# Own-side keys of a batch: rotate each tile, then normalise it by itself, in pieces spread over three units

**Profiler page.** The page is one execution under the profiler, slowest core; times in us unless marked ns, Lnnn a source line. Parts: engine busy times, 40 slices in busy tenths (PEclk is TensorE's granted clock), DMA queues, the critical chain, the costliest instruction groups (busy, mean ns, idle before and its releaser), DMA issues.

```text
span 868.5 us, 12007 instructions
## 1 busy us (share of the span) xinstructions
PE 743.7 (86%) x3761; PEld 584.0 (67%) x3764; DVE 605.3 (70%) x1128; ACT 415.8 (48%) x817; POOL 311.1 (36%) x356
## 2 busy tenths in 40 slices
PE   2704647379999999899998999989999999999997
PEld 2502333367776778667776687767888888888886
DVE  4896962666696676966779688777666666666665
ACT  1203324257665667557675566544434434434332
POOL 3054201655595565945579366630000000000000
PEclk9865868699999999999999999999999999999999
DMA  7413000000000000000000100012433233343321
GB/s 261 156 48 97 2 0 24 1 0 2 0 1 1 13 0 0 0 12 0 0 0 0 37 1 1 6 36 75 140 128 118 94 127 115 97 127 111 100 91 49
DMA packets 25117, 44.90 MB, mean 52 GB/s; under 512 B 2752, under 2 KB 9728, under 8 KB 24832
## 3 DMA queue, kind: packets, MB, share of 16 engines
q1 hardware_dynamic: 23552, 43.98, 15.6%
q10 hardware_dynamic: 1536, 0.56, 0.2%
HBM read 43.35 MB, written 1.18 MB: 51 GB/s over the span
## 4 chain that ended last, share of the span: by engine, by line
PE 66%; DVE 21%; issue 5%; ACT 4%; DMA 2%; SPq 1%; POOL 1%; DVEq 0%; ACTq 0%
PE ps L788 13%; PE ps L790 13%; PE ps L789 13%; PE ps L940 4%; PE ps L942 3%; PE ps L941 3%; PE ps L1002 3%; PE ps L1014 3%; DVE nmx L1410 3%; PE ps L1072 3%; DVE paT_lo L1320 2%; PE ps L1048 2%; DMA w2f<-in_w2T 1%; DVE qf L1487 1%; DVE XN L1202 1%
## 5 line engine op out<-in xcount | busy, mean ns | idle before, releaser
L788 PE MATMUL ps<-lnT_hi,W_hi 128*128 128x512 f32 x272 | 106.0, 390 | 0.0
L790 PE MATMUL ps<-lnT_hi,W_lo 128*128 128x512 f32 x272 | 105.8, 389 | 0.0
L789 PE MATMUL ps<-lnT_lo,W_hi 128*128 128x512 f32 x272 | 105.8, 389 | 0.0
L524 POOL TENSOR_TENSOR pa<-pa,rin 128x384 f32<-128x384 f32 (+1 forms) x64 | 62.6, 978 | 119.3 <-DVE rin L1428 119.2
L732 ACT ACTIVATE aT_hi<-aT 128x512 fp32r<-128x512 f32 x68 | 43.0, 632 | 109.3 <-DVE aT L1353 109.3
L619 ACT ACTIVATE paT_hi<-ps 128x512 fp32r<-128x512 f32 x112 | 62.8, 597 | 67.7 <-PE ps L1072 67.5
L625 ACT ACTIVATE pa<-ps,nbq,qsc 128x384 f32<-128x384 f32 (+1 forms) x128 | 91.9, 730 | 5.3 <-DVE nbq L1417 5.3
L1320 DVE TENSOR_TENSOR paT_lo<-ps,paT_hi 128x512 fp32r<-128x512 f32 x112 | 73.3, 679 | 17.1 <-ACT paT_hi L619 17.0
L1320 DVE TENSOR_TENSOR aT_lo<-aT,aT_hi 128x512 fp32r<-128x512 f32 x68 | 47.1, 693 | 47.2 <-ACT aT_hi L732 47.2
L1596 DVE TENSOR_TENSOR hT<-hT,cb 128x512 f32<-128x512 f32 x64 | 44.2, 691 | 41.1 <-ACT hT L726 38.2
L1410 DVE TENSOR_REDUCE nmx<-ps 128x2 f32<-128x768 f32 (+1 forms) x64 | 69.2, 1082 | 1.9 <-PE ps L1063 1.9
(11 more groups left out here) (239 smaller groups left out, 1864.3 us busy)
## 6 DMA issues: line engine op xcount, KB each, us to landing
cb<-c_rows SPq DMA_DIRECT2D x64, 256.0 KB, 3.5
kst<-in_experts SPq DMA_DIRECT2D x34, 384.0 KB, 3.0
stag<-in_wq SPq DMA_DIRECT2D x2, 1024.0 KB, 8.4
stag<-in_wo SPq DMA_DIRECT2D x2, 1024.0 KB, 5.5
X<-in_x SPq DMA_DIRECT2D x4, 256.0 KB, 4.8
ctxT<-in_ctxT_in SPq DMA_DIRECT2D x1, 1024.0 KB, 12.5
ctx_sb<-in_ctx_in SPq DMA_DIRECT2D x1, 1024.0 KB, 15.4
ctB<-in_ctxT_in SPq DMA_DIRECT2D x4, 256.0 KB, 2.5
```

Source lines behind the costliest of these rows:

```text
L524: nc.gpsimd.tensor_tensor(pa[:, s, i, 0:n], pa[:, s, i, 0:n], rin[:, s, i:i + 1].to_broadcast([P, n]), ALU.mult).then_inc(pn_done, 1)
L788: mm(out, lhs[0], rhs[0], start=start, stop=False)
L789: mm(out, lhs[0], rhs[1], start=False, stop=False)
L790: return mm(out, lhs[1], rhs[0], start=False, stop=stop)
```

**Old kernel.**

| what | us |
|---|---|
| median of three runs | 872.11 |
| profiled execution, its own time | 870.35 |
| span of the profile | 868.5 |
| TensorE matmul busy | 743.7 (86%) |
| VectorE busy | 605.3 (70%) |
| ScalarE busy | 415.8 (48%) |
| GpSimd busy | 311.1 (36%) |
| chain that ended last: TensorE, VectorE | 66%, 21% |

**Task.**

```python
def rms_norm(x, w, eps=EPS):
    var = jnp.mean(jnp.square(x), axis=-1, keepdims=True)
    return x * jax.lax.rsqrt(var + eps) * w
def rotate_half(x):
    x1, x2 = jnp.split(x, 2, axis=-1)
    return jnp.concatenate([-x2, x1], axis=-1)
q = rms_norm((x @ wq).reshape(B, L, 16, 128), q_norm_w)
k = rms_norm((x @ wk).reshape(B, L, 4, 128), k_norm_w)
v = (x @ wv).reshape(B, L, 4, 128)
k_ctx = rms_norm((h_ctx_kv @ wk_ctx).reshape(B, T, 4, 128), k_norm_w)
v_ctx = (h_ctx_kv @ wv_ctx).reshape(B, T, 4, 128)
q = q * cos + rotate_half(q) * sin
k = k * cos + rotate_half(k) * sin
k_full = jnp.concatenate([k_ctx, k], axis=1)       # 512 keys for 256 queries
v_full = jnp.concatenate([v_ctx, v], axis=1)
k_full, v_full = (jnp.repeat(a, 4, axis=2) for a in (k_full, v_full))
scores = jnp.einsum('blhd,bmhd->bhlm', q, k_full) * scale + mask
out = jnp.einsum('bhlm,bmhd->blhd', softmax(scores), v_full).reshape(B, L, 2048) @ wo
```

**Modification.** Scaling a row of a head commutes with the rotation. So the own-side tiles are rotated raw and multiplied by `krs` at the end, tile by tile, with four functions in place of two. For tile 2, the crossed product (two half-width operations) and the product with the cosines move to unit 4, the sum and the scaling to unit 5; for tile 3, crossed product and cosines move to unit 5, sum and scaling stand in unit 6. One slot of `kt2` serves both tiles. The counts of the semaphores follow, and TensorE's key transposes wait for two scalings per batch. In the batch before the loop (`not old`) all pieces stand together, in the place where the two whole functions stood.

```diff
@@ -1017,7 +1017,7 @@
 
                 def turn_keys(lo, hi):
                     if lo == 0:
-                        pe.wait_ge(kf_own, bn + 1)
+                        pe.wait_ge(kf_own, 2 * bn + 2)
                         pe.wait_ge(kf_ctx, bn + 1)
                     for g in range(lo, hi):
                         if old or g >= 2:
@@ -1441,31 +1441,33 @@
                     v.wait_ge(k_sq, 4 * bn + i + 1)
                     nc.vector.tensor_reduce(kss[:, i, :], heads(ksq), AX.X, ALU.add).then_inc(k_ssq, 1)
 
-                def norm_keys():
-
+                def turn_half(i):
+                    v.wait_ge(k_moved, 4 * bn + i + 1)
+                    if old or i == 3:
+                        v.wait_ge(kn_done, 2 * bn + i - 2)
+                    k, k2 = heads(kst[:, i, :]), heads(kt2[:, 1, :])
+                    nc.vector.tensor_tensor(k2[:, :, 0:h], k[:, :, h:DH], bc(SW[:, 1, i - 2, 0:h], NG, h), ALU.mult)
+                    nc.vector.tensor_tensor(k2[:, :, h:DH], k[:, :, 0:h], bc(SW[:, 1, i - 2, h:DH], NG, h), ALU.mult).then_inc(kr_done, 1)
+
+                def by_cos(i):
+                    v.wait_ge(kr_done, 4 * bn + 2 * i - 3)
+                    k = heads(kst[:, i, :])
+                    nc.vector.tensor_tensor(k, k, bc(CW[:, 1, i - 2, :], NG), ALU.mult).then_inc(kr_done, 1)
+
+                def add_turned(i):
+                    v.wait_ge(kr_done, 4 * bn + 2 * i - 2)
+                    nc.vector.tensor_tensor(kst[:, i, :], kst[:, i, :], kt2[:, 1, :], ALU.add).then_inc(kn_done, 1)
+
+                def norm_key(i):
                     v.wait_ge(krs_ready, bn + 1)
-                    v.wait_ge(k_moved, 4 * bn + 4)
-                    k4 = kst[:, 2:4, :].rearrange("p c (g d) -> p (c g) d", d=DH)
-                    nc.vector.tensor_tensor(k4, k4, krs[:, 2 * NG:4 * NG].unsqueeze(2).to_broadcast([P, 2 * NG, DH]),
-                                            ALU.mult).then_inc(kn_done, 1)
-                    v.wait_ge(kn_done, bn + 1)
-                    for t in range(2):
-                        k, k2 = heads(kst[:, 2 + t, :]), heads(kt2[:, t, :])
-                        nc.vector.tensor_tensor(k2[:, :, 0:h], k[:, :, h:DH], bc(SW[:, 1, t, 0:h], NG, h), ALU.mult)
-                        last = nc.vector.tensor_tensor(k2[:, :, h:DH], k[:, :, 0:h], bc(SW[:, 1, t, h:DH], NG, h), ALU.mult)
-                    last.then_inc(kr_done, 1)
+                    v.wait_ge(kn_done, 2 * bn + i - 1)
+                    k = heads(kst[:, i, :])
+                    nc.vector.tensor_tensor(k, k, krs[:, i * NG:(i + 1) * NG].unsqueeze(2).to_broadcast([P, NG, DH]), ALU.mult).then_inc(kf_own, 1)
 
                 def value_rests():
                     for i in range(4):
                         v.wait_ge(v_hi, 4 * bn + i + 1)
                         rest(cut(V, every, i), ps[:, 6 + i % 2, :]).then_inc(v_lo, 1)
-
-                def rope_keys():
-                    v.wait_ge(kr_done, 2 * bn + 1)
-                    k = kst[:, 2:4, :].rearrange("p c (g d) -> p c g d", d=DH)
-                    nc.vector.tensor_tensor(k, k, CW[:, 1, :, :].unsqueeze(2).to_broadcast([P, 2, NG, DH]), ALU.mult).then_inc(kr_done, 1)
-                    v.wait_ge(kr_done, 2 * bn + 2)
-                    nc.vector.tensor_tensor(kst[:, 2:4, :], kst[:, 2:4, :], kt2[:, :, :], ALU.add).then_inc(kf_own, 1)
 
                 def keys_rest(lo, hi):
                     for g in range(lo, hi):
@@ -1536,8 +1538,14 @@
                         shift(j + 1, 1)
                     if j == UB - 2 and new:
                         if not old:
-                            norm_keys()
-                        rope_keys()
+                            for i in (2, 3):
+                                turn_half(i)
+                                by_cos(i)
+                                add_turned(i)
+                            norm_key(2)
+                        else:
+                            add_turned(3)
+                        norm_key(3)
                     if old and keys(j) == 4:
                         probs(j, 3)
                     if ending and 3 <= j <= 5:
@@ -1547,14 +1555,17 @@
                         rest(cut(QT, every, j % 2), ps[:, 6, :]).then_inc(qT_lo, 1)
                     if s1:
                         sums(j + 1, 0)
-                    if j == UB - 3 and old and new:
-                        norm_keys()
                     if j == UB - 2 and old and new:
                         keys_rest(0, 2)
                     if s1:
                         sums(j + 1, 1)
                     if ending:
                         extra(j, 0)
+                    if j == UB - 4 and old and new:
+                        turn_half(2)
+                    if j == UB - 3 and old and new:
+                        add_turned(2)
+                        turn_half(3)
                     if old:
                         v.wait_ge(oT_hi, u + 1)
                         rest(cut(OT, every), ps[:, 7, :]).then_inc(oT_lo, 1)
@@ -1562,6 +1573,11 @@
                         extra(j, 1)
                     if old and new and 1 <= j <= 4:
                         key_sum(j - 1)
+                    if j == UB - 4 and old and new:
+                        by_cos(2)
+                    if j == UB - 3 and old and new:
+                        norm_key(2)
+                        by_cos(3)
                     if j == UB - 3 and not old:
                         for i in range(4):
                             key_sum(i)
```

**Estimate beforehand.** TensorE, nearly full until its key transposes wait for VectorE, bounds the middle batches. Gains of 3.6 to 5.7 us, less 0.2 per batch, net 3.0 to 5.1, plus about 1 from clock: 867 us, range 863.5 to 871.5.

**Outcome.** Change in run time: -0.46%.

The changed kernel takes 867.85 us, the median of five runs (866.32 to 869.34), against 872.11 us before: a ratio of 0.9954 with a 95% interval of 0.9934 to 0.9973, that is 2.4 to 5.8 us less. The profiled execution took 866.32 us with a span of 864.5 us, where before it was 870.35 and 868.5.

A forecast was written before the change was run, and what follows sets the result against it.

The forecast's parts named there:

- The wait lies on the path: Seventh unit, three middle batches: TensorE's key transposes wait 6.1 us in total for VectorE's last key operation, setting the end.
- That GpSimd, which ended at 260.03, is not what ends the wait: Seventh unit: GpSimd's context-key work ends at 260.03, VectorE's last key operations at 262.45, so GpSimd does not end the wait.
- Tail shorter by 1.2 us: Before the key transposes, one tile's addition and scaling, about 1.25 us, replace two whole-tile operations: 1.2 us less per batch.
- That the 3.4 us of key work in the sixth unit become four pieces of about 2.7 us, with up to 0.7 us more gained on the way: Sixth unit: shorter key work lets the second reciprocal and attention output's remainder go earlier, gaining up to 0.7 us per batch.
- The charge of 0.2 us in the sixth unit: Fifth unit's pieces overflow by 0.4 us and delay the sixth unit's maxima; TensorE waits little there: 0.2 us lost per batch.
- About 1 us from TensorE's clock: In the middle batches, the shorter stop keeps TensorE's clock up: about 1 us more, beyond the net 3.0 to 5.1 us.
- the larger chance: Chances given for the whole kernel: 0.58 faster, 0.36 within half a per cent, 0.06 slower.
- The way to the other side, 874 us by collisions with GpSimd: GpSimd stretches the fifth unit's pieces, the sixth starts 1.2 us late, GpSimd's end still holds the keys: 874 us.

**Why the prediction was nearly right, and which steps missed.**

**The main cause, outright.** A batch is worked in eight units, and in the seventh TensorE transposes the keys of the next batch. In both kernels these transposes wait for VectorE's last key operations, and those start when GpSimd has ended its 2.72 us multiplication of the context keys. GpSimd's next instruction marks that end, before and then after:

```profile
364.15 1.26 POOL L514 TENSOR_TENSOR qve<-qss,numbers 128x4 f32<-128x4 f32 x1
...
362.19 0.72 POOL L514 TENSOR_TENSOR qve<-qss,numbers 128x4 f32<-128x4 f32 x1
```

From there to the transposes it was 2.59 us before the change and is 1.52 us after it (364.15 to 366.74, and 362.19 to 363.71): 1.07 us less, because two operations of one tile stand there in place of two on both tiles. GpSimd itself ends 0.22 us later than before, counted from its first scaling of probabilities in the fifth unit. The difference, 0.85 us, is the gain in the start of the transposes, and the period of a batch shows nearly the same, 0.87 us (103.47 to 102.60). Over three batches that is 2.6 of the 4.3 us by which the median time fell.

**The wait lies on the path: right.** TensorE's wait for the keys fell from 6.1 to 2.8 us in three batches, and the time fell with it.

**That GpSimd, which ended at 260.03, is not what ends the wait: the wrong reading.** It does not end the wait, but it starts the work that does. A product of 128x2 elements stands ahead of the key operations, took 1.35 us and ended with GpSimd's operation in both kernels. With GpSimd's multiplication left out of the changed kernel, that product took 0.14 us, TensorE did not wait for the keys at all, and the period fell by a further 1.25 us.

The Trainium skill, "SBUF — State Buffer", section "Who interferes with whom", says that a VectorE instruction with two inputs in SBUF contends with a GpSimd instruction that reads SBUF, that this contention is an exclusive lock, and that the order of issue decides which of the two blocks. The trace agrees for the multiplication of the context keys: 1.35 us against 0.14 us, the end within 0.05 us of GpSimd's, while a remainder of the transposed probabilities, which reads PSUM, lay inside the same operation of the changed kernel (at 257.69) and took 0.68 us. For a narrow operation it does not agree: beside GpSimd's 2.91 us operation on 128x16 elements (from 243.67 in the changed kernel) two VectorE operations with two inputs in SBUF took 0.69 and 0.68 us (at 243.75 and 244.36), no longer than elsewhere.

**Tail shorter by 1.2 us: right, measured 1.07.**

**That the 3.4 us of key work in the sixth unit become four pieces of about 2.7 us, with up to 0.7 us more gained on the way: this step failed.** The pieces in the sixth unit took 3.62 us (1.90 and 1.72 around the attention output's remainder), because beside GpSimd's scalings of probabilities some of them stretched: 0.93 us for a half-tile product whose other half took 0.41, 1.19 us for a scaling that takes 0.69 in the seventh unit. The maxima of the seventh unit start 0.7 us later than before, not earlier, and TensorE's wait there for the transposed probabilities grew from 0.17 to 0.87 us; the wait for the transposed queries shrank from 1.40 to 0.70 us in turn. The credit of up to 0.7 us became a loss of 0.22 us, by which GpSimd ends later, and the gain per batch came out below the forecast range.

**The charge of 0.2 us in the sixth unit: right.** TensorE's wait there went from 0.27 to 0.44 us.

**About 1 us from TensorE's clock: 0.73 us came, in the first of the three batches alone; that the shorter stop brought it is not shown.** There the granted clock was 0.68 of full speed in the 3.5 us after the 2.02 us stop, between the levels of 1.2 and 2.4 GHz; after the 0.93 us stop it was 1.00. From the transposes to the value tiles it took 13.82 us before and 13.09 us after. But in the second and third batch a stop of 2.0 us left the clock at full speed, and with tile 3's product with the cosines back in the seventh unit stops of 1.7 us did so in all three.

**The sum.** Predicted were 1.0 to 1.7 us per batch net, and 0.87 came. The profiled spans differ by 4.0 us: three times 0.87, 0.73 of clock, and 0.7 that lies outside the middle batches (0.22 ahead of the changed code, 0.36 in the batch before the loop, 0.08 behind the attention). Neither the 0.22 nor the 0.36 is a gain of the change: for the second stretch two kernels with the same code there took 1.5 us longer than the changed kernel did (54.2 against 52.7 us). So 867.0 us came close to 867.85 in part by luck: the gain per batch was smaller than was summed, and some 1.4 us of the spans' difference lies in the clock of one batch and outside the middle batches; the ratio 0.9954 lies just inside the half per cent, where the larger chance had been given to more than that.

**The way to the other side, 874 us by collisions with GpSimd: not here, but close by.** With one 0.6 us product of tile 2 moved from the fifth unit to the sixth, the changed kernel took 877.17 us, and its period 105.7 us. With the reciprocal moved ahead alone in the kernel before it was 876.09 us; with the tail shortened alone, into the sixth unit, 879.65 us. The forecast had the time lost in waits for GpSimd; there was a second loss that it did not have. In all three batches of each of these kernels TensorE's clock fell after the stops, to 0.50 to 0.66 of full speed ahead of the key transposes. Its work from the transposed queries to the transposes then took 4.5 to 4.8 us in the second batch, in place of 2.7. So the gain came with the parts together, the shorter tail and the pieces in the fifth unit; pieces in the fifth unit without the shorter tail were not run.

**What to carry to other kernels.**

Where two engines exclude each other, an engine that is off the critical path can set its start: look for a tiny operation that takes over 1 us, and see whose operation ends with it. Price a piece that is moved by the operation of the other engine that it will meet at its new place, not by its own duration, and try the neighbouring places too. A stretch with many short operations on both engines can lose several times what one more piece costs alone. And read the granted clock beside every wait that grew: in the three slower kernels here the key transposes came 2 to 3 us later, and by estimate more than half of that went with the low clock behind the stops.

**What the runs showed that was not expected.**

The step is large. VectorE's addition for the transposed queries took 0.68, 0.83, 1.53 or 2.48 us, by whether it met none of GpSimd's two context-key operations, the end of the first, the middle of the first, or nearly the whole of the second. One more 0.6 us operation in the sixth unit cost 2.7 us of VectorE's time, by turns of waiting. TensorE's clock then added to the loss: stops of 1.19 and 2.34 us were followed by half the full clock, where in two of three batches before the change stops of 0.17, 1.39 and 2.0 us, as much in all, were not; what makes the difference was not tried. Why the turns line up well in the changed kernel and badly with one more piece is read from the rows, but no rule for it was tried; that is left open.
